# A dense part's last splits reordered, expert numbers read earlier on TensorE, and two more GpSimd drains in the expert blocks

**Trace summary.** How to read it: one execution, slowest core, us unless ns; L and a number is a source line. 1 busy time by engine, 2 the same in 40 slices (tenths; PEclk the granted TensorE clock), 3 DMA queues, 4 the chain that set the end, 5 groups by cost and what they waited for, 6 DMA issues and landing times. The chain is left out here.

```text
span 691.3 us, 13234 instructions
## 1 busy us (share of the span) xinstructions
PE 614.2 (89%) x4814; PEld 502.9 (73%) x4814; DVE 484.7 (70%) x948; ACT 350.3 (51%) x613; POOL 303.3 (44%) x366
## 2 busy tenths in 40 slices
PE   5647999979999989999789989797997999999994
PEld 4535677758888767787657766586885899989993
DVE  1685788586765678467676956756794788888882
ACT  2333655445544353743538564435673566566661
POOL 7331211026444357243614522010475677777744
PEclk9776999999999999999899999999998999999998
DMA  8329000000000000000520001068576766776740
GB/s 292 91 64 379 5 2 3 3 0 3 0 1 1 0 1 1 1 1 2 190 102 2 2 2 34 17 233 306 189 270 205 231 176 190 208 190 175 207 120 6
DMA packets 23372, 67.50 MB, mean 98 GB/s; under 512 B 5179, under 2 KB 10075, under 8 KB 22797
## 3 DMA queue, kind: packets, MB, share of 16 engines
q0 software_dynamic: 9952, 31.01, 15.6%
q1 hardware_dynamic: 13357, 35.65, 14.5%
HBM read 50.70 MB, written 16.66 MB: 97 GB/s over the span
## 5 line engine op out<-in xcount | busy, mean ns | idle before, releaser
L1265 PE MATMUL psum<-hT_split,wgu_split 128*128 128x512 f32 x408 | 101.5, 398 | 1.6 <-issue 1.3
L1265 PEld LDWEIGHTS psum<-hT_split,wgu_split 128*128 128x128 f32 x408 | 74.8, 188 | 17.6 <-issue 2.4
L2119 POOL TENSOR_TENSOR wgu_split<-expert_weights,wgu_split 128x512 fp32r<-128x512 f32 (+1 forms) x34 | 43.8, 1288 | 87.5 <-ACT wgu_split L1514 87.5
L1396 ACT ACTIVATE arena<-psum 96x1024 bf16<-96x1024 bf16 (+4 forms) x80 | 61.6, 811 | 36.7 <-PE psum L1161 15.4
L1478 ACT ACTIVATE arena<-psum 128x768 f32<-128x768 f32 x64 | 51.5, 809 | 49.0 <-PE psum L1211 48.6
L1367 PE MATMUL psum<-down_wide_high,hidden_split 128*128 128x320 f32 x322 | 75.6, 320 | 0.2 <-DVE hidden_split L1990 0.2
L1745 DVE TENSOR_REDUCE arena<-psum 128x2 f32<-128x512 f32 (+1 forms) x96 | 61.0, 685 | 19.3 <-PE psum L1180 19.1
L1282 PE MATMUL psum<-wd_split,hidden_split 128*128 128x256 f32 (+1 forms) x408 | 59.6, 296 | 1.0 <-DVE hidden_split L1864 1.0
L1230 PE MATMUL psum<-arena 128*32 128x256 f32 (+1 forms) x1024 | 51.1, 343 | 7.6 <-ACT arena L1478 5.7
L1282 PEld LDWEIGHTS psum<-wd_split,hidden_split 128*128 128x128 f32 (+1 forms) x408 | 53.1, 191 | 2.7 <-issue 2.0
L1367 PEld LDWEIGHTS psum<-down_wide_high,hidden_split 128*128 128x128 f32 x322 | 52.8, 189 | 0.5 <-issue 0.5
(11 more groups left out here) (217 smaller groups left out, 1515.3 us busy)
## 6 DMA issues: line engine op xcount, KB each, us to landing
expert_weights<-in_wgu SPq DMA_DIRECT2D x1, 4224.0 KB, 12.3
lora_rows_dram<-lora_rows_out SPq DMA_DIRECT2D x8, 512.0 KB, 5.1
lora_b<-in_wb SPq DMA_DIRECT2D x8, 448.0 KB, 4.4
gate_rows_dram<-base_rows_out SPq DMA_DIRECT2D x8, 448.0 KB, 4.9
up_rows_dram<-base_rows_out SPq DMA_DIRECT2D x7, 448.0 KB, 3.2
expert_weights<-in_wmod SPq DMA_DIRECT2D x6, 512.0 KB, 7.9
expert_weights<-in_wd SPq DMA_DIRECT2D x1, 2176.0 KB, 18.5
expert_weights<-in_wbase SPq DMA_DIRECT2D x1, 1792.0 KB, 9.2
```

What stands on the lines that cost most here:

```text
L1265: last = mm(pb, wgs[:, n % 2, w, c, int(kind == "u"), :], hTs[:, d, c, :], start=t == 0, stop=t == len(terms) - 1)
L1396: nc.scalar.activation(dst, src, ACT.Copy).then_inc(done[kind], 1)
L2119: gp.tensor_tensor(wgs[:, n % 2, 1, :, :, 0:nr], wgu0[:, :, :, i * P:i * P + nr], wgs[:, n % 2, 0, :, :, 0:nr].bitcast(F32), ALU.subtract)\
```

**Old kernel.**

| what | value |
|---|---|
| median of 3 runs | 693.73 us |
| profiled execution, its own time | 693.12 us |
| its span | 691.3 us |
| mean granted TensorE clock | 0.953 |
| PE / PEld busy | 614.2 us (89%) / 502.9 us (73%) |
| DVE / ACT / POOL busy | 484.7 (70%) / 350.3 (51%) / 303.3 us (44%) |
| largest shares of the chain that ended last | PE 22%, DVE 12%, DMA 5% |

**Reference program.**

```python
base_g = x @ base_gate                      # 256 -> 896
base_u = x @ base_up
for e in range(E):                          # E = 8, two experts for each token
    g = base_g + x @ gate_A[e] @ gate_B[e] * SCALING
    u = base_u + x @ up_A[e] @ up_B[e] * SCALING
    h = silu(g) * u
    oe = h @ base_down + h @ down_A[e] @ down_B[e] * SCALING
    out = out + we[..., None] * oe          # we: routing weight of expert e
```

**Patch.**

- `sD` moves from behind the up products of tile 5 to behind `sl` in tile 6, so behind tile 6's LoRA eviction on ScalarE.
- `sb` moves from tile 6 to the expert blocks, behind the inputs of block 1 and ahead of the sums of block 0.
- TensorE's first three reads of expert numbers move from ahead of the first input transposes to ahead of the products `bg` 7, `bu` 6 and `bu` 7, one each.
- GpSimd doubles block 0's LoRA rows before it waits for the base rows' stores, and block 1's after the first gather of base rows.
- GpSimd drains after the scatters of blocks 7 and 11 too; before, only after that of block 18.

```diff
-        tile(5, [("r5",), ("sA", 5)], [("sB", 5), ("sA", 6)], [("sD",)])
-        tile(6, [("sl",)], [("sB", 6), ("sb",)])
+        tile(5, [("r5",), ("sA", 5)], [("sB", 5), ("sA", 6)], [])
+        tile(6, [("sl",), ("sD",)], [("sB", 6)])
...
         inputs(1)
+        job("sb", banks=[])
         job("warm", 1, banks=[4])
         gate_sum(0)
...
+            first_experts = [("bg", (7,)), ("bu", (6,)), ("bu", (7,))]
...
+                if kind in ("bg", "xd", "bu") and (kind, key) in first_experts:
+                    pe.wait_ge(expert_ready, 1)
+                    load_expert(first_experts.index((kind, key)))
...
                 elif kind == "xt":
                     i, = key
-                    if i == 0:
-                        pe.wait_ge(expert_ready, 1)
-                        for e in range(3):
-                            load_expert(e)
...
                     for i in range(2):
                         gather_lora(i)
+                    twice(0)
                     for t in range(NT):
                         base_stored(pool, "bg", t)
                     gather_base(0, 0)
-                    for i in range(2):
-                        twice(i)
+                    twice(1)
...
-                    if i == NBLK - 5:
+                    if i in (NBLK // 3, NBLK // 2, NBLK - 5):
                         gp.drain()
```

**Forecast.** TensorE was taken to pace the blocks, stores and gathers the stretch ahead, successive scatters the end. Hand-over 0, drains +2.2 and 0, end -3.5 summed to -1.3, so 692.4 us; it leaned to 692.0, range 689.0 to 697.0.

**Outcome.** The kernel needs nearly the same time, 0.46% more.

The changed kernel took 696.95 us (median of 6 runs, 695.61 to 698.18); the kernel before took 693.62 us beside it (median of 6, 693.0 to 694.88). The ratio is 1.0046, 95% interval 1.0031 to 1.0061: slower by 3.3 us between the medians. The forecast of 692.0 us lay 5 us under it.

What follows compares the result with a forecast made beforehand.

Steps and rivals of the forecast that it cites:

- A drain's length grows with the indirect DMAs since the last one, 0.1 us each: GpSimd's drains: some 88 DMAs gave 8.45 us, so the new ones take about 4.4 and 1.5 us, the last 2.5.
- The first drain costs TensorE 2.2 us: Behind block 7's scatter: about 4.4 us of drain, less 1.5 us of slack and 0.67 us of TensorE idle time.
- The second drain costs nothing: Behind block 11's scatter: about 1.5 us of drain after 16 DMAs, costing TensorE nothing.
- The last scatter starts 3.5 us earlier against its data: At the end: with a short drain behind block 18, the last scatter starts with its data, a gain of 3.5 us.
- The hand-over cancels to 0, give or take 1: Ahead of the blocks: about 0.9 us gained without the three reads, offset by the LoRA down B split on VectorE.
- The rival in which every drain has the same length, 706 us: Each new drain stalls TensorE by 6.3 us, the tail gains nothing: 706 us; slower in any way had chance 0.25.

**Why the prediction was wrong.**

The main cause of the slowdown is the drain put behind block 7's scatter. It stopped GpSimd for 5.04 us, TensorE then waited 2.86 us for the doubled LoRA rows of block 12, and in that wait its clock fell to half; together 5.57 us of TensorE's time. The second new drain took 0.87 us more, and the end gave back 2.7 us. With both new drains taken out again, the blocks took 139.05 us, as before (139.00), and not 145.36. In the times, the two drains alone made the kernel before slower by a ratio of 1.0042 (1.0016 to 1.0068), and the reordering alone by 1.0029 (1.0008 to 1.0050); the whole change had 1.0046. The parts add up to more than the whole, so the times do not fix the shares, and these are read from the traces.

- **A drain's length grows with the indirect DMAs since the last one, 0.1 us each: right in kind, mis-sized.** The prediction had only one drain to read, 8.45 us after 88 DMAs, and drew the line through zero. The short drains were longer than that:

| indirect DMAs since the last drain | GpSimd idle behind the scatter |
|---|---|
| 16 | 2.85 us |
| 26 | 4.33 us |
| 42 (with the drain behind block 11 taken out) | 4.91 us |
| 46 | 5.04 us |
| 88 (before) | 8.45 us |

  From 46 to 88 it rises by 3.41 us in 42 DMAs, 0.08 us each, so by estimate about 1.4 us are left at none (5.04 - 46 x 0.08). The 26 lie 0.8 us above that line and the 42 0.2 us, so it is a rough one. Part of a figure is idle time that is there without a drain: 0.67 us behind the scatters of blocks 7 and 11, and 3.27 us behind block 18's, where the next scatter waits for this one to land. And the time since the last drain, or since the first gather, grew with the count in every run, so no run tells the two apart. The prediction gave 4.4, 1.5 and 2.5 us for the three; they were 5.04, 2.85 and 4.33. The sum over three is 12.2 us where one drain took 8.45: splitting is not free. The Trainium skill, "DMA: Bandwidth & Descriptors", section "SWDGE vs HWDGE vs iDMA", says that GpSimd computes the descriptors of its DMAs in software and appends them to rings from which the DMA engines take them. A cost per DMA that GpSimd owes would be in keeping with that; no run here shows what the drain does inside.

- **The first drain costs TensorE 2.2 us: this step failed; it cost 5.57.** The wait was 2.86 us. That is the drain's 5.04 us less the 2.2 us that the prediction allowed for, so the slack was read rightly and only the drain was longer. What was left out is that TensorE's clock fell when the array stood still. It was granted 0.50 from 608 to 614 us, and that cost nearly as much again. With 22 idle-filling matmuls in the wait the clock stayed at 1.00 and the loss at that place was 3.05 us instead of 5.57. The trace before had the warning: in the stretch from 520 to 530 us, which holds 3.44 us of idle time at the hand-over, the granted clock was 0.84. The Trainium skill, "TensorE: Matmul & The Clock Gate", section "Why this matters for your kernels", says to leave no long idle gaps between bursts of matmuls, since the clock then drops to half. The granted clock of 0.50 behind the 2.86 us of this trace agrees.

- **The second drain costs nothing: wrong by 0.9 us**, as it took 2.85 us and not 1.5. It would have cost more had the first been cheaper: with the filling matmuls it cost 2.24 us. GpSimd was then 1.2 us further behind TensorE when the second drain came, since TensorE had not been held up by its clock. So the two drains cost TensorE 5.3 us even at the full clock and 6.4 us as it was, where the prediction had 2.2.

- **The last scatter starts 3.5 us earlier against its data: 2.4 us in fact, so this term was too large.** Before, it started 3.51 us behind its data, after, 1.09 us. With no drain at all it was still 0.84 us. The span's part behind the last output fell by 2.7 us.

- **The hand-over cancels to 0, give or take 1: inside its bound in the two traces (0.6 us later), perhaps outside it in the times (1.8 us).** Moving the base down split brought nothing that the traces show: tile 7's LoRA eviction still waited for tile 6's store, 3.57 us and not 0.66. The reads are gone from the front of the transposes: these came 1.06 us after the doubled rows before and 0.14 us after. The LoRA down B split ahead of block 0's sums costs about 1.1 us: with it alone moved, block 0's way from its input transposes to its transpose of the down product took 20.61 us and not 19.53. In the changed kernel's trace it took 19.82 us, but there the low clock at the hand-over was half as long (3.4 us against 6.8), so the 0.6 us may flatter the change. Two of five traces with the whole reordering had the 6.8 us all the same. The reordering without the new drains ran at a ratio of 1.0029 (1.0008 to 1.0050), 1.8 us in the medians; where more than this 1.1 us would come from stays open. In the five traces with the whole reordering tile 7's LoRA eviction started 9.7 to 11.0 us after VectorE began to write the expert numbers, in the two with the old hand-over 9.5 us and with only the LoRA down B split moved 9.8 us, but no run isolates why.

- **The rival in which every drain has the same length, 706 us, fell too**: the drains were unequal, in the order of their counts.

The range, 689.0 to 697.0 us, just held the median of 696.95, but the forecast was a gain of 1.7 us and the kernel lost 3.3 us. The sum with the measured terms, for the two traces: 0.6 + 5.6 + 0.9 - 2.7 = 4.4 us, against 4.3 us between the spans. The forecast had 0 + 2.2 + 0 - 3.5.

**What to carry to other kernels.**

A wait put on a helper engine can cost twice where it outlasts TensorE's slack: once as the wait, and once as the matmuls that run at half clock behind it (2.86 us of waiting made 5.57 us of loss, 2.84 us made 4.54). Filling the wait with idle matmuls gained 2.5 us there, but 1.4 us of it was lost again at the next drain and no gain showed in the kernel's time. Here GpSimd's drain was a debt that grew with the indirect DMAs and had a fixed part; pay it once, where GpSimd has nothing to feed TensorE for as long as it lasts, and not in the loop. Without it the debt falls behind the last DMA: leaving all drains out took 697.83 us, where the same kernel with the one drain behind block 18's scatter took 694.44.

**What the runs showed of the hardware that was not expected.**

- The work behind a drain can't be dodged: with no drain the span ended 9.86 us after the last scatter's start, with one drain near the end 3.40 us.
- One short gap left the clock alone: in the kernel with the filling matmuls TensorE waited 2.05 us at the second drain and the granted clock stayed at 1.00. Gaps of 2.84 to 2.89 us at the first drain brought it to 0.50 in three kernels, for about 7 us in one and 3.4 us in two (read from the clock of 2 us windows), and the losses were 5.57, 4.60 and 4.54 us. In those two it fell only after TensorE had taken up its work again. At the hand-over a gap of 2.05 us, followed after 0.4 us of work by one of 1.1 us, brought it to 0.50 as well.
- In the two traces in which three reads of expert numbers on TensorE's sequencer, one behind the other, were the last thing ahead of the transposes, the array was idle for 3.44 and 3.45 us, so a read took at most about 1.1 us. One each ahead of three products, they cost far less: the 36 matmuls of those three products began at 513.15 us and their successor at 521.14 us, 7.99 us against 7.29 us before; it was 8.26 us in the kernel without the new drains.
